# A fused deformable convolution and expert layer: the first slots of an image, and the place of its normalisation chain

**Profiler page.** One profiled execution on the slowest core, in us unless ns is written; L12 is line 12 of the kernel. 1 busy time (PEld: TensorE's weight loads), 2 busy tenths in 40 slices (PEclk: granted clock), 3 DMA queues, 4 the chain that ended last, 5 costly groups with the idle time before them and its releaser, 6 DMA issues. The chain is left out here.

```text
span 3368.0 us, 57591 instructions
## 1 busy us (share of the span) xinstructions
PE 3176.8 (94%) x19496; PEld 2643.0 (78%) x19496; DVE 2734.8 (81%) x6951; ACT 1683.7 (50%) x3249; POOL 1805.7 (54%) x2312
## 2 busy tenths in 40 slices
PE   5798998978999999999899999999999999999999
PEld 3476776766788888887788888888888888888888
DVE  3488888879788888888888888888889999999543
ACT  3455555555454555454455455555445555555211
POOL 0276666656555555554455565555556666666100
PEclk9899999999999999999999999999999999999999
DMA  7899999999899999999899998999999999999201
GB/s 256 268 397 370 396 373 376 394 392 360 283 329 346 332 342 343 337 351 353 281 331 346 322 359 317 352 320 348 326 329 354 353 368 345 371 353 354 107 32 47
DMA packets 338739, 1087.36 MB, mean 323 GB/s; under 512 B 36816, under 2 KB 91632, under 8 KB 338192
## 3 DMA queue, kind: packets, MB, share of 16 engines
q0 software_dynamic: 259200, 943.83, 76.5%
q1 hardware_dynamic: 79248, 139.86, 11.5%
HBM read 1000.23 MB, written 83.33 MB: 322 GB/s over the span
## 5 line engine op out<-in xcount | busy, mean ns | idle before, releaser
L432 POOL DMA_INDIRECT corners<-table,entry x1800 | 1693.8, 941 | 1165.3 <-PE p_turn L619 713.9
L848 DVE SCALAR_TENSOR_TENSOR p_blend<-corners,weight,p_blend 128x256 f32<-128x256 f32 x3600 | 1493.1, 483 | 386.0 <-ACT p_blend L462 380.1
L634 PE MATMUL p_acc<-val,wdef 128*128 128x256 f32 x7200 | 1722.4, 383 | 0.0
L634 PEld LDWEIGHTS p_acc<-val,wdef 128*128 128x128 f32 x7200 | 1312.4, 192 | 144.5
L471 ACT ACTIVATE val<-p_turn 128x512 f32<-128x512 f32 x900 | 536.0, 596 | 1208.6 <-PE p_turn L619 1163.3
L462 ACT ACTIVATE p_blend<-corners,small,weight 128x256 f32<-128x256 f32 x1800 | 957.8, 563 | 185.4 <-DMA corners<-table,entry 147.7
L848 DVE SCALAR_TENSOR_TENSOR corners<-corners,weight,p_blend 128x256 f32<-128x256 f32 x1800 | 779.2, 474 | 0.0
L619 PE MATMUL p_turn<-idn,corners 128*128 128x128 f32 x3600 | 576.6, 281 | 113.8 <-DVE corners L848 105.4
L619 PEld LDWEIGHTS p_turn<-idn,corners 128*128 128x128 f32 x3600 | 428.4, 144 | 256.7 <-issue 181.3
L745 PE MATMUL p_moe<-xm,wexp 128*128 128x256 f32 x1800 | 469.0, 383 | 0.0
L745 PEld LDWEIGHTS p_moe<-xm,wexp 128*128 128x128 f32 x1800 | 333.8, 190 | 53.9 <-issue 12.8
(11 more groups left out here) (99 smaller groups left out, 1447.1 us busy)
## 6 DMA issues: line engine op xcount, KB each, us to landing
table<-turned SPq DMA_DIRECT2D x240, 224.0 KB, 6.0
corners<-table,entry POOLq DMA_INDIRECT x1800, 6.2
xin<-x_in_dram SPq DMA_DIRECT2D x20, 1280.0 KB, 10.7
x<-x_in_dram SPq DMA_DIRECT2D x20, 1280.0 KB, 10.5
out_dram<-x SPq DMA_DIRECT2D x20, 1280.0 KB, 9.3
wdef<-w_deform_dram SPq DMA_DIRECT2D x1, 2304.0 KB, 8.6
table<-strip SPq DMA_DIRECT2D x8, 168.0 KB
wexp<-w_expert_dram SPq DMA_DIRECT2D x1, 1024.0 KB, 10.3
```

The source lines that it names most:

```text
L432: nc.gpsimd.indirect_dma_start(corners[:, local % RING, :], None, tables[step.sample][:, :], bass.IndirectOffsetOnAxis(ap=entry[j][:, t, k ...
L634: mm = nc.tensor.matmul(p_acc[j % 2][:, PIX * m:PIX * (m + 1)], wdef[:, HALVES * k + h, P * m:P * (m + 1)], val[:, l % 2, h, :], start=(k ...
L848: nc.vector.scalar_tensor_tensor(out=corners[:, unit, 0:CH] if c == 3 else acc, in0=corners[:, unit, CH * c:CH * (c + 1)], scalar=weight[j ...
```

**Timings so far.**

- time before (median of 3, range): 3370.2 us (3368.85 to 3370.39)
- the profiled execution: time, span: 3369.85 us, 3368.0 us
- TensorE busy: 3176.8 us, 94% of the span
- VectorE busy: 2734.8 us, 81%
- GpSimd, ScalarE busy: 1805.7 us, 54%; 1683.7 us, 50%
- TensorE waits for VectorE's blends (`p_turn` after `corners`): 105.4 us in 103 places
- TensorE waits for the sums, 2nd, 3rd and 4th image start: 3.98, 4.12, 4.12 us
- TensorE waits for the first normalised patch, same starts: 3.03, 2.81, 2.81 us
- first logits of an image; logits mid-image: 1.87 us; 0.95 us

**Task.**

```python
def _gn(v, G=32, eps=1e-5):
    g = v.reshape(B_, G, C_ // G, H_, W_)
    m = jnp.mean(g, axis=(2, 3, 4), keepdims=True)
    s = jnp.var(g, axis=(2, 3, 4), keepdims=True)
    return ((g - m) / jnp.sqrt(s + eps)).reshape(v.shape)

# x: (4, 256, 80, 80) float32
# layer 0: a 3x3 convolution gives two offsets per tap and pixel; each tap is a
# bilinear blend of four gathered corners; the 9 blended taps meet w_deform
x = x + deform_conv(_gn(x), offset_conv(_gn(x), w_off), w_deform)
# layer 1: per pixel, the best of 4 experts by t @ Wr, and a shared one
x = x + moe(_gn(x), Wr, We, Ws, top_k=1)
```

**Modification.** The x1 chain and the first patch's expert work go from ahead of the first strip into its first slots, when the step before has sampled an image and this step samples one too (`late_chain`, three of the four image ends). Slot 0 holds VectorE's part up to the sums, behind that slot's blend; slot 1 the group means, and VectorE's middle and end behind its blend; slot 2 ScalarE's root; slot 3 the normalised patch, the logits and the route; slots 4 to 8 the masks and all eight expert products of the first patch. The sums go to the bank `p_moe` instead of `p_table`. A patch's accumulator is chosen by its number in the image (`g % 2`) and not by its column (`j % 2`), and the last patch of a strip is finished at slot 3 of the next strip, not at slot 0. The next image's statistics end at slot 36 instead of 39 of the last strip, its chain comes two slots sooner, and ScalarE's six staging pieces, all in slot 44 before, are spread over slots 42 to 44.

```diff
-STAT_FROM, STAT_TO = 8, 39
+STAT_FROM, STAT_TO = 8, 36
+GN_X_AT = TAPS * (COLS - 1) + 1
+STAGE_AT = {6: [0], 7: [1, 2, 4, 5], 8: [3]}
+        self.late_chain = self.expert is not None and not self.only_expert
+GN_SUMS_AT = 1
+GN_ROOT_AT = 2
+LATE_LOGITS_AT = 3
+LATE_MASKS = [4, 5, 6]
+LATE_PRODUCTS = {4: [0, 1], 5: [2, 3], 6: [4, 5], 7: [6], 8: [7]}
+        x1_sums = p_moe[:, 0:2 * HALVES]
+        x_sums = p_table[:, 0, 0:2 * HALVES]
...
 (scalar, strip_body, after copy_val(l + 1) and scale_corner(l + 3))
+                        if step.late_chain and first and l == GN_ROOT_AT:
+                            gn_take_root(chain_of[i - 1, "x1"])
+                            act.wait_ge(gn_dve, GN_OPS * (chain_of[i - 1, "x1"] + 1))
+                        if step.late_chain and first and l == LATE_LOGITS_AT:
+                            normalize_patch(STRIPS * step.expert, 0, False)
...
-                                if k == 5:
+                                if l == GN_X_AT + 3:
                                     gn_take_root(chain_of[i, "x"])
-                                if k == 8:
+                                if k == min(STAGE_AT):
                                     act.wait_ge(gn_dve, GN_OPS * (chain_of[i, "x"] + 1))
...
-                                    for piece in range(STAGE):
-                                        stage(0, piece, True)
+                                for piece in STAGE_AT.get(k, []):
+                                    stage(0, piece, True)
...
 (tensor, conv_pair)
-                if k == 0:
-
-                    pe.wait_ge(x1_done, START + COLS * q + (j if j == 0 else j - 1))
+                g = COLS * q + j
+                if k == 0 and g > 0:
+
+                    pe.wait_ge(x1_done, START + g - 1)
...
-                        mm = nc.tensor.matmul(p_acc[j % 2][:, PIX * m:PIX * (m + 1)],
+                        mm = nc.tensor.matmul(p_acc[g % 2][:, PIX * m:PIX * (m + 1)],
...
+            def gn_group_sums_x1(chain, patches_out):
+
+                pe.wait_ge(gn_dve, GN_OPS * chain + GN_A)
+                pe.wait_ge(out_ready, START + patches_out)
+                group_sums(x1_sums)
...
+            def late_expert_part(i, q, l):
+
+                g = COLS * q
+                if l == GN_SUMS_AT:
+                    gn_group_sums_x1(chain_of[i - 1, "x1"], g)
+                if l == LATE_LOGITS_AT:
+                    logits(g, 0, False)
+                for n in LATE_PRODUCTS.get(l, []):
+                    expert_products(g, 0, n // HALVES, [n % HALVES], False)
+                    if n == 0:
+                        spread_masks(g, 0, False)
+                if l == TAPS - 1:
+                    logits(g + 1, 1, False)
...
 (tensor, strip_body, behind turn_pair(l + 1), conv_pair(l), table and offset work)
-                        if step.expert is not None:
+                        if step.late_chain and first and j == 0:
+                            late_expert_part(i, STRIPS * step.expert, l)
+                        elif step.expert is not None:
                             expert_part(STRIPS * step.expert + s, j, k, last)
...
 (tensor, the steps)
-                if step.expert is not None:
-                    logits(COLS * STRIPS * step.expert, 0, step.only_expert)
...
-                if step.sample is not None:
-                    tables_done = CHUNKS * STRIPS * min(step.sample + 2, IMAGES)
-                    gn_group_sums(chain_of[i, "x1"], tables_done)
...
 (vector)
+            def last_patch_and_sums(chain, image):
+
+                finish_patch(STRIPS * (image + 1) - 1, STRIPS - 1, COLS - 1)
+                dve.wait_ge(x1_stats, HALVES * COLS * STRIPS * (image + 1))
+                gn_before(chain, stat_x1)
+                if image > 0:
+                    finish_output(STRIPS * image - 1, COLS - 1, False)
...
 (vector, strip_body)
+                        late = step.late_chain and first
-                        if step.sample is not None and l == 0 and not first:
-
-                            finish_patch(STRIPS * step.sample + s - 1, s - 1, COLS - 1)
                         if step.sample is not None and not (last and step.last_sample and l + 2 >= PAIRS):
                             blend(STRIPS * step.sample + s, l + 2)
+                        if late and l == 0:
+                            last_patch_and_sums(chain_of[i - 1, "x1"], step.expert)
+                        if late and l == 1:
+                            gn_middle(chain_of[i - 1, "x1"], x1_sums)
+                            gn_after(chain_of[i - 1, "x1"], scale_x1, shift_x1, False)
...
-                            if k == 0:
+                            if k == 0 and not (late and j == 0) or late and l == LATE_LOGITS_AT:
                                 route(COLS * q + j)
-                            if k == 2 or k == 4 or k == 6:
+                            if late and j == 0:
+                                if k in LATE_MASKS:
+                                    mask_pixels(COLS * q + j, j, 1 + LATE_MASKS.index(k), False)
+                            elif k == 2 or k == 4 or k == 6:
                                 mask_pixels(COLS * q + j, j, k // 2, False)
...
                         if step.sample is not None and k == 3 and j:
                             finish_patch(STRIPS * step.sample + s, s, j - 1)
+                        elif step.sample is not None and k == 3 and not first:
+                            finish_patch(STRIPS * step.sample + s - 1, s - 1, COLS - 1)
...
 (vector, the steps)
-                if step.expert is not None and not step.only_expert:
-                    finish_output(STRIPS * step.expert + STRIPS - 1, COLS - 1, False)
...
-                if step.sample is not None:
-                    finish_patch(STRIPS * step.sample + STRIPS - 1, STRIPS - 1, COLS - 1)
-                    dve.wait_ge(x1_stats, HALVES * COLS * STRIPS * (step.sample + 1))
-                    gn_before(chain_of[i, "x1"], stat_x1)
-                    gn_middle(chain_of[i, "x1"])
-                    gn_after(chain_of[i, "x1"], scale_x1, shift_x1, False)
```

More of the change, by code:

```diff
@@ L550, in final_body, with strip_body @@
                     normalize_patch(STRIPS * step.expert + s, j + 2, True)
-            def strip_body(i, step, s, last):
+            def strip_body(i, step, s, first, last):
                 if step.only_expert:
@@ L595, in _ @@
                     copy_val(0, 0)
-                if step.expert is not None:
+                if step.only_expert:
+                    gn_take_root(chain_of[i - 1, "x1"])
                     act.wait_ge(gn_dve, GN_OPS * (chain_of[i - 1, "x1"] + 1))
-                    for j in range(2 if step.only_expert else 1):
-                        normalize_patch(STRIPS * step.expert, j, step.only_expert)
-                each_strip(step, lambda s, first, last: strip_body(i, step, s, last))
-                if step.sample is not None:
-                    gn_take_root(chain_of[i, "x1"])
+                    for j in range(2):
+                        normalize_patch(STRIPS * step.expert, j, True)
+                each_strip(step, lambda s, first, last: strip_body(i, step, s, first, last))
         @block.tensor
@@ L710, in gn_group_sums, with group_sums @@
                 pe.wait_ge(table_copied, START + tables_done)
-                nc.tensor.matmul(p_table[:, 0, 0:2 * HALVES], gmean[:, :],
+                group_sums(x_sums)
+            def gn_group_sums_x1(chain, patches_out):
+                pe.wait_ge(gn_dve, GN_OPS * chain + GN_A)
+                pe.wait_ge(out_ready, START + patches_out)
+                group_sums(x1_sums)
+            def group_sums(bank):
+                nc.tensor.matmul(bank, gmean[:, :],
                                  mv[:, :, :].rearrange("p h v -> p (h v)"), start=True, stop=True
@@ L807, in strip_body @@
                                 offset_part(q, beside(PART_AT, l), l)
-                        if step.expert is not None:
+                        if step.late_chain and first and j == 0:
+                            late_expert_part(i, STRIPS * step.expert, l)
+                        elif step.expert is not None:
                             expert_part(STRIPS * step.expert + s, j, k, last)
-                        if last and step.refill is not None and l == TAPS * (COLS - 1) + 4:
+                        if last and step.refill is not None and l == GN_X_AT + 1:
                             done = 0 if step.table is None else CHUNKS * STRIPS * (step.table + 1)
@@ L818, in _ @@
                     turn_pair(0, 0)
-                if step.expert is not None:
-                    logits(COLS * STRIPS * step.expert, 0, step.only_expert)
                 if step.only_expert:
+                    gn_group_sums_x1(chain_of[i - 1, "x1"], COLS * STRIPS * step.expert)
+                    logits(COLS * STRIPS * step.expert, 0, True)
```

(23 more changed lines are left out.)

**Predicted.** TensorE was taken to bound the kernel. At each of three starts some 7 us of waits, 2 more if the clock falls, replace 10.5: net about 3 us, 9 in all, giving 3361 us, between 3345 and 3373.

**Effect.** About level: a run takes 0.18% less time than it did.

| | before | after |
|---|---|---|
| median (range), 19 runs each | 3370.8 us (3363.84 to 3378.84) | 3364.52 us (3358.39 to 3370.49) |
| ratio after to before | | 0.9982, 95% interval 0.9975 to 0.9988 |
| span of the profiled execution | 3368.0 us | 3364.2 us |

The kernel is faster by 0.18%, about 6 us by the ratio (4 to 8 by the interval). The two waits at an image start that the earlier trace rows show are gone, and others stand in their place.

The account below looks back on a forecast made before the run.

Parts of the forecast that it names:

- TensorE bounds the kernel and up to 31 us can be won: From the second image on TensorE sets the span; about 10.5 us lost at each of three changed image starts.
- A wait of about 3 us ahead of slot 3: At an image start, VectorE waits for ScalarE's root, which stands behind a copy and a scaling: about 3 us.
- A wait of about 2.5 us ahead of slot 2: At an image start, part of the gap comes back ahead of slot 2, VectorE doing both blends and chain: about 2.5 us.
- Waits of 1 to 2 us around logits and route: At an image start, a further piece of the gap comes back around logits and route: 1 to 2 us.
- The clock was given as 2 us more in case it fell: At an image start, 2 us on top of some 7 us of waits if TensorE's clock still falls.
- Net 3 us at each start: At three image starts, waits of some 7 us replace 10.5, 2 more with the clock: net about 3 us each, 9 in all.
- Shorter statistics slots and alternating accumulators move no wait: These parts of the change were said to move no wait that the trace shows.
- The fourth image's end: The image end ahead of the experts alone was said to keep its order, so only three of four ends change.

**Why the prediction held in its sum, and where its steps missed.**

The main cause of the measured outcome, 0.9982 of the time before where some 31 us (0.9%) stood at three image starts: TensorE's idle time was filled with convolution, but each convolution needs a blend from VectorE, and VectorE meets the moved chain in program order, so that 28 of the 31 us come back as new waits and slow matmuls. In the changed kernel VectorE stands 1.70 us at the third image's start for ScalarE's root with a blend due behind it, and TensorE waits 3.04 us for that blend and then convolves at about half the clock (granted 0.52). Letting VectorE make one more blend before scale and shift, with ScalarE's wait for them moved along, took the kernel to 0.9953 (0.9936 to 0.997). The Trainium skill says in "PSUM — Partial Sum Buffer", section "Engine vs sequencer instructions", that VectorE's and ScalarE's queues are strict FIFO; the trace agrees, with those 1.70 us of VectorE idle ahead of a blend whose inputs were there: put ahead of scale and shift, it ran at once.

- TensorE bounds the kernel and up to 31 us can be won: nothing measured speaks against it. The new waits and slow instructions add up to 28 us where the old ones were 31, and the fastest kernel here, with two of the new waits cut, won some 21 us (0.9937).
- A wait of about 3 us ahead of slot 3, VectorE standing for the root: right in cause and size in this trace, 3.04, 3.04 and 2.92 us at the three starts. With one more blend ahead of scale and shift it fell to 0.66 and 0.67 us at the first two of them and was gone at the last.
- A wait of about 2.5 us ahead of slot 2 for the chain between two blends: only at the fourth image's start, as 1.86 us for the sums and 1.60 for the blend. At the second and third TensorE came late itself and found the blend done; in the kernel that waits for the staged strip only where it is read, it waited 0.55 and 1.15 us there.
- That came from a step that was missing: TensorE waits for the staged strip ahead of an image's first slot. The old gap hid it; with the gap filled it cost 3.08 and 2.21 us. Moving the wait to the work that reads the strip brought the kernel only to 0.9975 (0.9963 to 0.9988), not clear of 0.9982, and small waits for blends came in its place. On top of the blend ahead of scale and shift it gave 0.9937 (0.9921 to 0.9952) for 0.9953 (0.9936 to 0.997), which is not clear either: in the traces the waits at these two starts fell from 7.6 to 6.0 us and no convolution was slow any more, but the way through them became shorter by only 0.9 us.
- Waits of 1 to 2 us around logits and route: did not come. VectorE stands 2.66 us for the logits at the third start, but TensorE's next blends are done by then, and it goes on without a wait.
- The clock was given as 2 us more in case it fell. It fell at all three starts, at two of them twice, and the slow instructions cost 9.7 us in all, where they cost 10.2 before. The net of 3 us at a start leaves this term almost at nothing; it was the most mis-sized.
- Net 3 us at each start, 9 in all, 3361 us; measured about 6 us, 3364.5 us, inside the range. The two terms that were too small, the staged strip and the clock, were partly offset by waits ahead of slot 2 and around the logits that did not come, so the sum is nearer than its steps, and in that it was lucky. By the rows the three starts gave back about 3 us and not 9. A gain of more than 0.2% was given a chance of 0.53; the measured 0.18% lies just short of it.
- Shorter statistics slots and alternating accumulators move no wait: held at the image starts. With these parts alone and the chain left in its place the kernel took 0.9992 (0.9981 to 1.0002), and its waits at the third image's start were 4.12 and 2.80 us as before; in the last slots of the first image TensorE's waits went from 8.6 to 7.8 us. No effect on the time was shown, and an effect of a few us is not excluded.
- The fourth image's end was said to keep its order. It does not: VectorE finishes the last patch ahead of the last output there. Putting the old order back gave 0.9979 against 0.9982, so no effect of it was shown.

Open: the three starts differ by 1.7 us between the one trace before and the one after, the whole spans by 3.8, the medians by 6.3. Two traces with the same three starts differed by 2.6 us there. Where the measured 6 us lie, in the moved chain, in the other parts (0.9992, with an interval that meets 0.9982's) or in part in chance between executions (the runs of either kernel spread over 12 to 15 us), was not settled.

**What to carry to other kernels.**

When a gap on the bounding engine is filled with other work, ask which engine feeds that work and what stands in that engine's queue: a chain that waits for a third engine has to be cut at the wait, with a unit of the feeding work between its halves. Here one blend between the middle and the end of the chain was worth some 10 us, where the move of the whole chain had brought about 6. Waits that stood in the shade of the gap, here 3.08 and 2.21 us for a staged strip, come to light when it closes; look for them before the move is judged, and expect the next wait behind them.

**What the runs showed of the hardware that was not expected.**

The granted clock did not go by the longest wait. In the changed kernel it was at its half level, 0.50, behind a wait of 2.21 us at the third image's start; with the staged strip waited for later it stayed at 1.00 over the second start, with a wait of 2.98 us and a convolution of 1.89 us behind it, and in the same run the convolution behind a wait of 2.97 us at the third start took 3.11 (granted 0.58). Even the same start differs from trace to trace: at the fourth, with waits of 1.86 and 1.60 us in both, the next convolution took 1.89 us in the changed kernel, and the one behind the following 2.92 us took 2.97; in the kernel that differs only at the last image's end the first of them took 3.62 us, the wait behind it shrank to 1.14, and the second took 1.89. The Trainium skill describes in "TensorE: Matmul & The Clock Gate", section "Part 1: The HAM clock gate (the "warmup" mystery)", a gate with two levels that follows how busy the engine has been, and says that its phase varies from run to run; the two levels and the spread agree with these traces. Part of what the cut waits brought shows as this clock: over 37 us at the second and third start it is 0.91 and 0.91 in the changed kernel, 0.95 and 0.95 with scale and shift behind the next blend, 1.00 and 0.95 with the staged strip waited for later, and 1.00 and 1.00 with both, in one trace each.
